# A spectral layer and two 3x3 convolutions on eight cores: the modes formed in two parts by channels, the first slices of x loaded in pieces

## The chip, the cores and the metric

The kernel runs on the eight cores of one Trainium2 chip. Each core makes two of the sixteen output images and exchanges nothing with the others. The metric is device time in microseconds (us) of the slowest core. The profiled execution is shown on its slowest core, core 5, unless a row says otherwise.

## The reference, cut to what matters

The input x has 16 images, 64 channels, 128 rows and 128 columns. The first layer is spectral, the second a residual block:

```
# layer 0
x_ht   = hartley_2d(x)                         # over rows and columns
out_ht = zeros; out_ht[:, :, :20, :20] = mix(x_ht[:, :, :20, :20], w1)
#   mix: 0.5*(e(a,w) - e(an,wn) + e(a,wn) + e(an,w)), an and wn mirrored modes, e = einsum('bixy,ioxy->boxy')
y = hartley_2d(out_ht) / (128*128)
y = gaussian blur of y, radius 4, over images, channels, rows and columns, edges repeated
y = y * (|fftfreq(128)| <= 0.25)               # a mask over the columns
# layer 1
o = bn0(y); o = conv3x3(o, w1); o = prelu(bn1(o)); o = conv3x3(o, w2); o = bn2(o) + y
return prelu(o)
```

Only 20 x 20 modes of each image are kept. The blur over images makes each output image depend on four neighbours on either side, so a core with two images reads ten.

## The kernel before, in words

**The stage of x.** x comes as 32 slices (`NX`) of two channels and ten images each: 128 partitions are the rows of the image, the free dimension is (image, channel, column), 1,280 KB a slice. `ring` has five buffers for them (`XR`). SyncE (SP) issues all loads on one queue, in program order: the table `fwd`, `ident`, the slices, the normalisation parameters (`pcol`, `prow`), the table `f2tab`, ten pieces of the mixing weights (`wmix`) into the same ring, the convolution weights and constants. Before slice n it waits until slice n-5 has been read for the last time (`x_lo_ready`). Slices 0 to 27 are one DMA each; the last four come in two pieces, the very last in three (`X_PIECES`, `LAST_PIECES`).

Products of float32 are made from two shorter parts. For each piece of a slice ScalarE (ACT) copies `ring` to `x_hi` (L521), VectorE (DVE) subtracts to get `x_lo` (L778), and TensorE (PE) multiplies: 20 products of `x_hi` with the two parts of `fwd` (L1028) and 10 of `x_lo` with the first part (L1034), all summed in one bank, which gives 40 row functions of 2 images (80 partitions) by 256 columns. `x_hi` and `x_lo` have two buffers; PE's count of finished slices (`x_used`) lets ACT go on. Of slice n-1, ACT copies the sum to `rows_sb` (L510), PE turns it by two transposes, placed between the two groups of products of slice n (L1008), and DVE copies the result into `tbuf` (L768), with the columns of the image on the partitions and (function, image, channel) in the free dimension.

**The modes.** After the last slice PE forms the modes from `tbuf` and the table `f2_sb` (L1048): for each of 20 row modes and both functions one product, its weights all 2 x 64 (image, channel) columns of `tbuf`, its moving operand 92 columns of the table (`MODES_WIDE`; 21 are used). Nine outer row modes go to PSUM bank 5 and eleven inner ones to bank 6. A float32 product appears as two instructions in the profile, so this is 80 matmuls. ACT copies each bank into `hbuf` (L530 to L532 for the outer, L535 for the inner modes); then GpSimd (POOL) and DVE, each with half of the cases, add and subtract mirrored modes into `xx` (L304, L305): eight instructions each for the outer modes (`cut` 0) and eight for the inner. PE mixes the channels from `xx` and the weights in `ring` (L1065, 200 instructions), first with the outer part of `xx`.

**What stands beside it.** DVE computes variances (L728 to L731) ahead of the first sums, the refined square root (L745 to L748) between the two groups of sums, signs and coefficients behind them. ACT's square root (L526) is ahead of its copies of the modes. POOL waits for the last of the weights (`prep_in`) and splits the convolution weights (L452 to L468), which DVE (u_rest) and PE wait for (`w_split`) before the first convolution (L1147).

**The rest** (smoothing over channels L1089, inverse transform L1113, two convolutions with their transposes, stores) follows on PE in an order written out by hand; the diff leaves it as it is. `keep_busy` (L1016) issues products that nobody reads.

Of the kernel before, what the change touches and what calls it, by code (L numbers as in the profile page):

```python
# [13 lines left out]
B = IMAGES // CORES  # L14
# [21 lines left out]
HALVED = 4  # L36
# [9 lines left out]
MODES_WIDE, MIX_WIDE = 92, 112  # L46
# [20 lines left out]
MODES_BANK = (5, 6)  # L67

# [54 lines left out]

def z_bank(b, n):
    return (Z_BANK if b else Z_BANK_FIRST)[n]


def conv_seq_kernel(nc, x, wmix, wconv, pcol, prow, fwd, f2tab, cblur, ytab, lift, rowfun, ident, out):
    with ExitStack() as ctx:
# [28 lines left out]
        f2_sb = sb("f2_sb", [128, 2 * KE * KE + MODES_WIDE], stack=first)  # L158
        prow_sb = sb("prow_sb", [128, 5, 128], stack=first)
# [3 lines left out]
        tbuf = sb("tbuf", [128, NF, B, C], stack=first)  # L163
# [44 lines left out]
        late_in = [[sem(f"late_in{n}_{h}") for h in range(len(LAST_PIECES))] for n in range(HALVED)]  # L208
# [7 lines left out]
        modes_out = sem("modes_out")  # L216
        zeroed = sem("zeroed")
        pool_sums = sem("pool_sums")
# [63 lines left out]
        def x_pieces(n):  # L282


            for h, (i0, i1) in enumerate(LAST_PIECES if n == NX - 1 else X_PIECES):
                landed = (late_in[n - NX + HALVED][h], 16) if n >= NX - HALVED else (x_in[n % XR], 16 * (n // XR + 1))
                yield slice(i0 * XW, i1 * XW), XS * n + h + 1, landed

# [57 lines left out]
        def _(sp):  # L346
            def load(n):

                src = x[n] if n < NX else wmix[:, (n - NX) * XL:(n - NX + 1) * XL]
                if n < NX - HALVED:  # L350
# [5 lines left out]
                for h, (i0, i1) in enumerate(LAST_PIECES if n == NX - 1 else X_PIECES):  # L356
                    part = slice(i0 * XW, i1 * XW)
                    if h < XS:

                        sp.wait_ge(x_lo_ready, XS * (n - XR) + h + 1 + (h > 0 and n - XR == NX - 1))  # L360
                    landed = late_in[n - NX + HALVED][h] if n < NX else w_in[n % XR][h]
# [36 lines left out]
        def _(pool):  # L398

            for cut in range(2):  # L400
                pool.memset(xx[cut][:, :], 0.0)
# [35 lines left out]

            for cut in range(2):

                pool.wait_ge(modes_out, cut + 1)  # L440
# [63 lines left out]
        def _(act):  # L504
# [10 lines left out]
            for n in range(NX):  # L515
# [13 lines left out]
            act.wait_ge(modes_full, 1)  # L529
            act.activation(hbuf[:, 0:OUTER, :], bank[:, MODES_BANK[0], 0:OUTER * KE].rearrange("p (i j) -> p i j", j=KE), ACT.Copy)  # L530
            act.activation(hbuf[:, K:KE, :], bank[:, MODES_BANK[0], 0:KE].rearrange("p (i j) -> p i j", j=KE), ACT.Copy)
            act.activation(hbuf[:, KE - OUTER:K, :], bank[:, MODES_BANK[0], OUTER * KE:(2 * OUTER - 1) * KE].rearrange(  # L532
                "p (i j) -> p i j", j=KE), ACT.Copy).then_inc(modes_out, 1)
            act.wait_ge(modes_full, 2)
            act.activation(hbuf[:, OUTER:KE - OUTER, :], bank[:, MODES_BANK[1], 0:(KE - 2 * OUTER) * KE].rearrange(  # L535
                "p (i j) -> p i j", j=KE), ACT.Copy).then_inc(modes_out, 1)
# [178 lines left out]
        def _(dve):  # L715
# [50 lines left out]
            def take_turned(n):  # L766
                dve.wait_ge(turned, n + 1)
                dve.tensor_copy(tbuf[:, :, :, n * XC:(n + 1) * XC].rearrange("p f b c -> p c b f"),  # L768
# [14 lines left out]
            variances()  # L783
# [3 lines left out]
            for cut in range(2):  # L787

                dve.wait_ge(modes_out, cut + 1)
# [3 lines left out]
                if cut == 0:  # L793
                    refine_root()
# [199 lines left out]
        def _(pe):  # L994

            pe.wait_ge(fwd_hi_ready, 1)
            pe.wait_ge(fwd_lo_ready, 1)
            pe.wait_ge(ident_in, 16)  # L1000

            def turn_rows(n):

                pe.wait_ge(rows_ready, n + 1)
                if n >= 2:
# [11 lines left out]

            for n in range(NX):
                if n >= 2:
# [22 lines left out]
            pe.wait_ge(f2_in, 16)  # L1042
            pe.wait_ge(rows_out, NX)
            for bk, modes in zip(MODES_BANK, (OUTER_MODES, INNER_MODES)):
                for k, e in enumerate(modes):
                    for f in range(2):
                        at = (f * KE + e) * KE
                        last = pe.matmul(bank[:, bk, k * KE:k * KE + MODES_WIDE],  # L1048
                                         tbuf[:, f * K + e % K, :, :].rearrange("w b c -> w (b c)"),
                                         f2_sb[:, at:at + MODES_WIDE], start=f == 0, stop=f == 1)  # L1050
                last.then_inc(modes_full, 1)
# [250 lines left out]
def tables():  # L1302
# [22 lines left out]
    ca, sa = np.cos(ang * ke)[None, :, None], np.sin(ang * ke)[None, :, None]  # L1325
    f2 = np.stack([cw[:, None] - sa * cw1[:, None] - ca * sw1[:, None],
                   -sw[:, None] - ca * cw1[:, None] + sa * sw1[:, None]], 1)
# [94 lines left out]
```

## Time and profile before

| what | value |
|---|---|
| median of three runs | 337.62 us (337.57 to 337.77) |
| the profiled execution | 337.15 us, its span 335.6 us on the slowest core, 331.7 us on the fastest |
| PE matmul / weight load busy | 291.9 us (87%) / 282.3 us (84%) |
| DVE, ACT, POOL busy | 240.2 us (72%), 210.8 us (63%), 101.8 us (30%) |
| DMA | 59.70 MB, mean 178 GB/s; 331 to 347 GB/s in most of the first half |
| the chain that ended last | PE 50%, DMA 22%, DVE 10%, issue 5%, ACT 5%, POOL 3% |

The span is the time from the first to the last instruction of the program on the core; the time of the run is a little longer. The chain that ended last is followed back from the last instruction: at each step to what released it. An engine's busy share is a mean over stages that have different limits, so it has to be read stage by stage.

### The profile page before, as it was taken

The page shows a single profiled execution, that of the slowest core. Times are in us where ns is not written, and L with a number is a line of the kernel's source. Part 1 is how long each engine was busy: PE and PEld are TensorE (multiplying, and loading weights), DVE is VectorE, ACT ScalarE, POOL GpSimd, SP SyncE. Part 2 cuts the span into 40 slices and gives each one's busy share as a digit, 9 for nine tenths or more (in the row PEclk, how much of TensorE's full clock was granted, in tenths as well). Part 3 has the DMA queues.
Part 4 walks back from the last instruction along what each step waited for, and adds up shares of the span by engine and source line. Part 5 has one row for each costly group of instructions (what it writes and reads, how often), then busy time and mean ns, then how long its engine had stood idle before and what let it go on. Part 6 is the DMA issues. An engine that isn't in the chain of part 4 may idle for free.

```text
span 335.6 us, 6885 instructions; the slowest of 8 cores (331.7 to 335.6 us)
## 1 busy us (share of the span) xinstructions
PE 291.9 (87%) x2329; PEld 282.3 (84%) x2329; DVE 240.2 (72%) x358; ACT 210.8 (63%) x314; POOL 101.8 (30%) x121
## 2 busy tenths in 40 slices
PE   0499999998998999999999999999999999966700
PEld 0499999997998999899998798999999999966700
DVE  0378889887886888656555448998886888998510
ACT  2476766775775778110125568798998999974610
POOL 8000000000000000022884038476565457772300
PEclk9999999999999999999999999999999999978965
DMA  6999999999999999997000000000000005950097
GB/s 165 331 326 335 341 331 334 342 331 347 340 336 340 332 339 313 338 325 239 4 2 2 1 0 2 2 0 4 2 0 2 0 2 141 223 142 0 20 282 201
DMA packets 9514, 59.70 MB, mean 178 GB/s; under 512 B 1292, under 2 KB 2056, under 8 KB 4872
## 3 DMA queue, kind: packets, MB, share of 16 engines
q1 hardware_dynamic: 9320, 58.21, 54.2%
q10 hardware_dynamic: 160, 1.05, 1.2%
q8 instruction: 20, 0.33, 0.4%
q14 instruction: 14, 0.11, 0.1%
HBM read 50.87 MB, written 8.39 MB: 177 GB/s over the span
## 4 chain that ended last, share of the span: by engine, by line
PE 50%; DMA 22%; DVE 10%; issue 5%; ACT 5%; POOL 3%; POOLq 0%; SPq 0%; DVEq 0%; ACTq 0%
DMA ring<-in_x_dram 22%; PE bank L1206 12%; PE bank L1028 7%; PE bank L1065 7%; PE bank L1147 7%; DVE x_lo L778 5%; PE bank L1183 3%; PE bank L1113 3%; PE bank L1034 3%; PE bank L1048 3%; PE bank L1242 3%; ACT x_hi L521 2%; PE bank L1159 2%; DVE v_lo L890 1%; DVE mixed L815 1%
## 5 line engine op out<-in xcount | busy, mean ns | idle before, releaser
L778 DVE TENSOR_TENSOR x_lo<-ring,x_hi 128x1280 fp32r<-128x1280 f32 (+1 forms) x65 | 92.6, 1466 | 19.4 <-ACT x_hi L521 19.3
L521 ACT ACTIVATE x_hi<-ring 128x1280 fp32r<-128x1280 f32 (+1 forms) x65 | 78.3, 1249 | 38.7 <-DMA ring<-in_x_dram 38.7
L1028 PE MATMUL bank<-x_hi,fwd_split 128*80 128x256 f32 x640 | 82.9, 285 | 17.4 <-ACT x_hi L521 17.3
L1028 PEld LDWEIGHTS bank<-x_hi,fwd_split 128*80 128x80 f32 x640 | 77.4, 151 | 19.7 <-issue 19.5
L1206 PE MATMUL bank<-v_hi,w_hi 128*128 128x256 f32 x144 | 43.5, 302 | 6.0 <-DVE v_lo L890 3.1
L304 POOL TENSOR_TENSOR xx<-hbuf 64x40 f32<-64x40 f32 (+1 forms) x8 | 2.7, 338 | 141.2 <-ACT hbuf L532 138.3
L1034 PE MATMUL bank<-x_lo,fwd_split 128*80 128x256 f32 x320 | 44.6, 286 | 0.0
L1206 PE MATMUL bank<-v_hi,w_lo 128*128 128x256 f32 x144 | 41.5, 288 | 0.0
L1206 PE MATMUL bank<-v_lo,w_hi 128*128 128x256 f32 x144 | 41.4, 288 | 0.0
L632 ACT ACTIVATE obuf<-y,coef 64x256 f32<-64x256 f32 (+2 forms) x51 | 35.8, 702 | 4.2 <-DVE y L919 3.7
L1034 PEld LDWEIGHTS bank<-x_lo,fwd_split 128*80 128x80 f32 x320 | 37.7, 150 | 0.0
L1206 PEld LDWEIGHTS bank<-v_hi,w_hi 128*128 128x128 f32 x144 | 28.3, 197 | 6.9 <-issue 6.5
L413 POOL TENSOR_TENSOR v_f<-act_f 128x512 f32<-128x512 f32 x18 | 21.0, 1167 | 25.5 <-DVE act_f L875 25.5
L1206 PEld LDWEIGHTS bank<-v_lo,w_hi 128*128 128x128 f32 x144 | 28.4, 197 | 0.3
L1206 PEld LDWEIGHTS bank<-v_hi,w_lo 128*128 128x128 f32 x144 | 28.3, 196 | 0.0
L425 POOL TENSOR_TENSOR pq<-m 128x256 f32<-128x256 f32 x18 | 15.9, 882 | 38.6 <-ACT m L660 34.4
L890 DVE TENSOR_TENSOR v_lo<-v_f,v_hi 128x1024 fp32r<-128x1024 f32 x18 | 25.0, 1391 | 1.8 <-ACT v_hi L649 1.4
L875 DVE SCALAR_TENSOR_TENSOR act_f<-neg,coef,bank 128x512 f32<-128x512 f32 x18 | 13.4, 743 | 14.6 <-ACT neg L626 14.6
L1065 PE MATMUL bank<-xx,ring 128*128 128x112 f32 x200 | 22.5, 275 | 0.0
L1065 PEld LDWEIGHTS bank<-xx,ring 128*128 128x128 f32 x200 | 22.4, 192 | 0.0
L768 DVE COPY tbuf<-bank 128x160 f32<-128x160 f32 x32 | 14.5, 454 | 10.1 <-PE bank L1008 9.6
L649 ACT ACTIVATE v_hi<-v_f 128x1024 fp32r<-128x1024 f32 x18 | 19.1, 1062 | 2.3 <-PE bank L1242 1.6
(133 smaller groups left out, 504.8 us busy)
## 6 DMA issues: line engine op xcount, KB each, us to landing
ring<-in_x_dram SPq DMA_DIRECT2D x28, 1280.0 KB, 15.6
out_dram<-obuf SPq DMA_DIRECT2D x14, 512.0 KB, 5.8
ring<-in_wmix_dram SPq DMA_DIRECT2D x10, 640.0 KB, 18.2
ring<-in_x_dram SPq DMA_DIRECT2D x7, 640.0 KB, 14.4
out_dram<-obuf ACTq DMA_DIRECT2D x2, 512.0 KB, 10.1
w_f<-in_wconv_dram SPq DMA_DIRECT2D x1, 768.0 KB
f_sb<-in_f2tab_dram SPq DMA_DIRECT2D x1, 487.0 KB, 15.4
ring<-in_x_dram SPq DMA_DIRECT2D x1, 384.0 KB, 13.8
```

The source lines that it names most:

```text
L413: pool.tensor_tensor(v[:, :, 0:4:3, :], a[:, :, 0:N].rearrange("p e (h s) -> p e s h", s=2), a[:, :, 2:2 + N].rearrange("p e (h s) -> p e ...
L425: pool.tensor_tensor(pair_part(pq, ne, 0), m1, m2, ALU.add)
L521: act.activation(x_hi[:, n % 2, part], ring[:, n % XR, part], ACT.Copy).then_inc(x_hi_ready, 1)
L632: last = act.activation(dst, src, ACT.Copy, scale=sign)
L649: last = act.activation(v_hi[:, at:at + 4], v_f[:, (G * b + j) % AR], ACT.Copy)
L778: dve.tensor_tensor(x_lo[:, n % 2, part], ring[:, n % XR, part], x_hi[:, n % 2, part].bitcast(F32), ALU.subtract).then_inc(x_lo_ready, 1)
L890: last = dve.tensor_tensor(v_lo[:, at:at + 4], v_f[:, n % AR], v_hi[:, at:at + 4].bitcast(F32), ALU.subtract)
L1028: pe.matmul(full, fwd_split[:, t, i * NF:i * NF + BF], x_hi[:, n % 2, i * XW:(i + 1) * XW], start=i + t == 0, stop=False)
L1034: last = pe.matmul(full, fwd_split[:, 0, i * NF:i * NF + BF], x_lo[:, n % 2, i * XW:(i + 1) * XW], start=False, stop=i == BI - 1)
L1065: last = pe.matmul(flat[:, at:at + MIX_WIDE], ring[:, n % XR, m * 128:(m + 1) * 128], xx[cut][:, x_at:x_at + MIX_WIDE], start=True, stop=True)
L1147: last = pe.matmul(bank[:, z_bank(b, n), 0:12 * NP], w[:, 2 * kh + t, :], v[:, 12 * k + t:12 * k + t + 12, :], start=m == 0, stop=m == len ...
L1206: last = pe.matmul(dst, w[:, 2 * m + t, :], src, start=t == 0 and k == 0 and m == ms[0], stop=t == 1 and k == 2 and m == 2)
```

## The change

- The mode products are made in two parts of 32 channels: `tbuf` is laid out as (function, part, image, channel of the part), and a product has 64 weight columns and 48 moving columns in place of 128 and 92. Part 0 needs slices 0 to 15 only; its 20 row modes are formed two at a time ahead of slices 18 to 27. ACT copies part 0 out behind slices 23 (outer) and 29 (inner). Part 1 is formed after the last slice; ACT copies image 0 of it and DVE image 1.
- DVE's variances move behind the first group of sums, the refined root behind the second; ACT's square root moves behind its copies.
- Slice 0 is loaded in pieces of 3 and 7 images, slices 1 and 2 in two pieces of 5. `ident` is loaded behind slice 0; PE waits for it at the first transpose.
- The table `f2tab` shrinks from 487 KB to six vectors of 21 numbers for each partition, is loaded behind slice 3, and POOL makes the full table from it by eight products and sums.
- PE makes nine products of zeros (`WARM`), in two instructions each, ahead of its first real one, as soon as POOL has zeroed `xx[0]`.

The diff, cut to its core:

```diff
+FIRST_PIECES = ((0, 3), (3, 10))
+FIRST_HALVED, HALVED = 3, 4
+WARM = 9
-MODES_WIDE, MIX_WIDE = 92, 112
+MODES_WIDE, MIX_WIDE = 48, 112
+CH = C // 2
+MODES_EARLY = {n: (2 * (n - 18), 2 * (n - 18) + 1) for n in range(18, 28)}
+EARLY_OUT = {23: 0, 29: 1}
...
-        tbuf = sb("tbuf", [128, NF, B, C], stack=first)
+        tbuf = sb("tbuf", [128, NF, 2, B, CH], stack=first)
...
+        def modes_pieces(b, part, cut):
+            rows, src = slice(b * C + part * CH, b * C + (part + 1) * CH), bank[b * CH:(b + 1) * CH, MODES_BANK[cut]]
+            runs = ((OUTER, KE - OUTER, 0),) if cut else ((0, OUTER, 0), (K, KE, 0), (KE - OUTER, K, OUTER))
+            for i0, i1, k0 in runs:
+                yield hbuf[rows, i0:i1, :], src[:, k0 * KE:(k0 + i1 - i0) * KE].rearrange("p (i j) -> p i j", j=KE)
...
 SyncE:
             sp.dma_start(fwd_sb[:, :], fwd).then_inc(fwd_in, 16)
+            load(0)
             sp.dma_start(ident_sb[:, :], ident).then_inc(ident_in, 16)
-            for n in range(NX):
+            for n in range(1, NX):
                 load(n)
+                if n == FIRST_HALVED:
+                    sp.dma_start(f2_base[:, :, :], f2tab).then_inc(f2_in, 16)
...
-            sp.dma_start(f2_sb[:, :], f2tab).then_inc(f2_in, 16)
...
 GpSimd, ahead of the sums:
+            pool.memset(f2_sb[:, 2 * KE * KE:], 0.0)
+            pool.tensor_tensor(f2_part[:, 0], sa, cw1, ALU.mult)
+            link(pool.tensor_tensor(f2_part[:, 1], ca, sw1, ALU.mult))
+            link(pool.tensor_tensor(f2_part[:, 0], f2_part[:, 0], f2_part[:, 1], ALU.add))
...
 ScalarE, in the loop over slices:
+                if n in EARLY_OUT:
+                    act.wait_ge(modes_full, EARLY_OUT[n] + 1)
+                    for b in range(B):
+                        for dst, src in modes_pieces(b, 0, EARLY_OUT[n]):
+                            last = act.activation(dst, src, ACT.Copy)
+                    last.then_inc(early_modes_out, 1)
             take_rows(NX - 1)
+            for cut in range(2):
+                act.wait_ge(modes_full, cut + 3)
+                for dst, src in modes_pieces(0, 1, cut):
+                    last = act.activation(dst, src, ACT.Copy)
+                last.then_inc(modes_out[0], 1)
             act.wait_ge(inv_ready, 1)
             act.activation(root[:, :], inv[:, :], ACT.Sqrt).then_inc(root_ready, 1)
...
 VectorE, behind the last slice:
-            variances()
             dve.wait_ge(zeroed, 1)
             for cut in range(2):
-                dve.wait_ge(modes_out, cut + 1)
+                dve.wait_ge(modes_full, cut + 3)
+                for dst, src in modes_pieces(1, 1, cut):
+                    last = dve.tensor_copy(dst, src)
+                last.then_inc(modes_out[1], 1)
+                dve.wait_ge(modes_out[1], cut + 1)
+                dve.wait_ge(modes_out[0], cut + 1)
+                dve.wait_ge(early_modes_out, cut + 1)
                 for r in range(2):
                     last = sums_of_mirrored(dve, 1 - r, r, cut)
                 last.then_inc(dve_sums, 1)
                 if cut == 0:
-                    refine_root()
+                    variances()
+            refine_root()
...
 TensorE:
+            pe.wait_ge(xx_zeroed, 1)
+            for _ in range(WARM):
+                pe.matmul(bank[0:BF, SPARE_BANK, 0:XW], xx[0][:, 0:BF], xx[0][:, 0:XW], start=True, stop=True)
...
+            def form_modes(part, ks):
+                for at_k in ks:
+                    cut = int(at_k >= len(OUTER_MODES))
+                    k = at_k - cut * len(OUTER_MODES)
+                    e = (OUTER_MODES, INNER_MODES)[cut][k]
+                    for f in range(2):
+                        at = (f * KE + e) * KE
+                        last = pe.matmul(bank[0:B * CH, MODES_BANK[cut], k * KE:k * KE + MODES_WIDE],
+                                         tbuf[:, f * K + e % K, part].rearrange("w b c -> w (b c)"),
+                                         f2_sb[:, at:at + MODES_WIDE], start=f == 0, stop=f == 1)
+                    if at_k in (len(OUTER_MODES) - 1, K - 1):
+                        last.then_inc(modes_full, 1)
             for n in range(NX):
+                if n in MODES_EARLY:
+                    if n == 18:
+                        pe.wait_ge(f2_made, 1)
+                        pe.wait_ge(rows_out, 16)
+                    form_modes(0, MODES_EARLY[n])
...
             pe.wait_ge(rows_out, NX)
-            for bk, modes in zip(MODES_BANK, (OUTER_MODES, INNER_MODES)):
...
+            pe.wait_ge(early_modes_out, 2)
+            form_modes(1, range(K))
```

## Rows read from the trace of the kernel before

**Rows 1.** The page: busy tenths of the DMA engines in 40 slices of the span.

```profile
DMA  6999999999999999997000000000000005950097
```

**Rows 2.** The chain that ended last: start us, length us, what.

```profile
31.75 15.60 DMA ring<-in_x_dram
...
120.77 2.56 PE bank L1028 x20
```

**Rows 3.** Stretches: busy us (x instructions) of PE, PEld, DVE, ACT, POOL, clock, DMA, GB/s.

```profile
4.00:6.00 2.00, 0.00 (x0) 0.00 (x0) 0.00 (x0) 1.85 (x2) 2.00 (x3) 1.00 0.73 138
...
85.10:139.20 54.10, 52.24 (x449) 51.37 (x448) 45.24 (x43) 36.39 (x42) 0.00 (x0) 1.00 0.99 334
...
150.20:172.60 22.40, 22.40 (x202) 22.40 (x202) 12.92 (x70) 2.22 (x9) 13.59 (x19) 1.00 0.31 103
```

**Rows 4.** Timeline of PE, slices 17 to 31: start us, us, what.

```profile
81.33 2.55 PE L1028 MATMUL bank<-x_hi,fwd_split 128*80 128x256 f32 x20 [1.50 <-ACT x_hi L521]
...
85.04 2.51 PE L1028 MATMUL bank<-x_hi,fwd_split 128*80 128x256 f32 x20
...
88.72 2.52 PE L1028 MATMUL bank<-x_hi,fwd_split 128*80 128x256 f32 x20
...
139.20 0.85 PE L1016 MATMUL bank<-x_hi,fwd_split 128*80 128x512 f32 x3
```

**Rows 5.** Weight loads by line and shape: xcount | busy us, mean ns of one.

```profile
L1028 PEld LDWEIGHTS bank<-x_hi,fwd_split 128*80 128x80 f32 x640 | 77.4, 151 | 19.7 <-issue 19.5
...
L1048 PEld LDWEIGHTS bank<-f_sb,tbuf 128*128 128x128 f32 x80 | 9.0, 192 | 0.4 <-issue 0.4
```

**Rows 6.** Timeline of all engines from the modes to the mixing.

```profile
141.17 9.14 PE L1048 MATMUL bank<-f_sb,tbuf 128*128 128x92 f32 x80
...
142.34 1.78 DVE L731 RECIPROCAL inv<-var 128x259 f32<-128x259 f32 x1
...
145.49 0.26 ACT L530 ACTIVATE hbuf<-bank 128x105 f32<-128x105 f32 x1 [0.86 <-PE bank L1048]
...
146.11 0.29 POOL L304 TENSOR_TENSOR xx<-hbuf 64x40 f32<-64x40 f32 x1 [138.30 <-ACT hbuf L532]
...
148.12 0.27 POOL L305 TENSOR_TENSOR xx<-hbuf 64x40 f32<-64x40 f32 x1
...
150.15 22.51 PE L1065 MATMUL bank<-xx,ring 128*128 128x112 f32 x200
```

**Rows 7.** The same timeline, POOL's weight splitting and the first convolution.

```profile
160.05 0.45 POOL L452 TENSOR_TENSOR prow_sb<-prow_sb,root 128x128 f32<-128x128 f32 x1 [6.59 <-DMA rowfun_sb<-in_rowfun_dram]
...
175.79 2.35 POOL L468 TENSOR_TENSOR w_lo<-w_g,w_hi 128x1024 fp32r<-128x1024 f32 x1
...
185.50 0.46 PE L1147 MATMUL bank<-u_hi,w_hi 128*128 128x504 f32 x1 [0.75 <-DVE u_lo L864]
```

**Rows 8.** DVE's groups by line and shape, a copy out of PSUM.

```profile
L843 DVE COPY ring<-bank 128x384 f32<-128x384 f32 x2 | 1.1, 554 | 0.4 <-PE bank L1089 0.4
```

**Rows 9.** Timeline of DVE and of POOL, a DVE subtraction beside POOL and one alone.

```profile
224.25 1.76 DVE L890 TENSOR_TENSOR v_lo<-v_f,v_hi 128x1024 fp32r<-128x1024 f32 x1
...
242.18 1.21 DVE L890 TENSOR_TENSOR v_lo<-v_f,v_hi 128x1024 fp32r<-128x1024 f32 x1
...
224.90 1.72 POOL L426 TENSOR_TENSOR pq<-m 128x256 f32<-128x256 f32 x1
```

**Rows 10.** SyncE's issues at the start: start us, us, what.

```profile
1.53 0.40 SPq L365 DMA_DIRECT2D ident_sb<-in_ident_dram  x1
1.98 101.02 SPq L354 DMA_DIRECT2D ring<-in_x_dram  x28
```

**Rows 11.** A stretch of PE near the end: busy us (x instructions), granted clock, DMA.

```profile
297.50:300.80 3.30, 3.30 (x18) 0.50 0.38 114
```

**Rows 12.** PE on core 4: the start of slice 17 and of the modes.

```profile
80.24 1.02 PE L1028 MATMUL bank<-x_hi,fwd_split 128*80 128x256 f32 x7 [0.27 <-ACT x_hi L521]
...
138.79 2.44 PE L1048 MATMUL bank<-f_sb,tbuf 128*128 128x92 f32 x20
```

More of the change, by code:

```diff
@@ L119, with pieces_of, in_pieces, whole_until @@
 BUSY_ROWS, BUSY_TURNED, BUSY_SMOOTHED = 3, 3, 5
+def pieces_of(n):
+    return FIRST_PIECES if n == 0 else LAST_PIECES if n == NX - 1 else X_PIECES
+def in_pieces(n):
+    return n < FIRST_HALVED or NX - HALVED <= n < NX
+def whole_until(n):
+    return sum(not in_pieces(m) for m in range(n % XR, n + 1, XR))
 def z_bank(b, n):
@@ L158, in conv_seq_kernel @@
         f2_sb = sb("f2_sb", [128, 2 * KE * KE + MODES_WIDE], stack=first)
+        f2_base = sb("f2_base", [128, 6, KE], stack=first)
+        f2_part = sb("f2_part", [128, 2, KE, KE], stack=first)
         prow_sb = sb("prow_sb", [128, 5, 128], stack=first)
@@ L207, in conv_seq_kernel @@
         x_in = [sem(f"x_in{s}") for s in range(XR)]
-        late_in = [[sem(f"late_in{n}_{h}") for h in range(len(LAST_PIECES))] for n in range(HALVED)]
+        piece_in = {n: [sem(f"piece_in{n}_{h}") for h in range(len(pieces_of(n)))] for n in range(NX) if in_pieces(n)}
         w_in = [[sem(f"w_in{s}_{h}") for h in range(XS)] for s in range(XR)]
@@ L215, in conv_seq_kernel @@
         modes_full = sem("modes_full")
-        modes_out = sem("modes_out")
+        modes_out = [sem(f"modes_out_{e}") for e in ("act", "dve")]
+        early_modes_out = sem("early_modes_out")
+        f2_made = sem("f2_made")
         zeroed = sem("zeroed")
+        xx_zeroed = sem("xx_zeroed")
         pool_sums = sem("pool_sums")
@@ L349, in load @@
                 src = x[n] if n < NX else wmix[:, (n - NX) * XL:(n - NX + 1) * XL]
-                if n < NX - HALVED:
+                if n < NX and not in_pieces(n):
                     if n >= XR:
@@ L355, in load @@
                     return
-                for h, (i0, i1) in enumerate(LAST_PIECES if n == NX - 1 else X_PIECES):
+                for h, (i0, i1) in enumerate(pieces_of(n)):
                     part = slice(i0 * XW, i1 * XW)
-                    if h < XS:
+                    if n >= XR and h < XS:
                         sp.wait_ge(x_lo_ready, XS * (n - XR) + h + 1 + (h > 0 and n - XR == NX - 1))
-                    landed = late_in[n - NX + HALVED][h] if n < NX else w_in[n % XR][h]
+                    landed = piece_in[n][h] if n < NX else w_in[n % XR][h]
                     sp.dma_start(ring[:, n % XR, part], src[:, part]).then_inc(landed, 16)
             sp.dma_start(fwd_sb[:, :], fwd).then_inc(fwd_in, 16)
+            load(0)
             sp.dma_start(ident_sb[:, :], ident).then_inc(ident_in, 16)
-            for n in range(NX):
+            for n in range(1, NX):
                 load(n)
+                if n == FIRST_HALVED:
+                    sp.dma_start(f2_base[:, :, :], f2tab).then_inc(f2_in, 16)
             for dst, src in ((pcol_sb[:, :], pcol), (prow_sb[:, :, :], prow)):
                 sp.dma_start(dst, src).then_inc(norm_in, 16)
-            sp.dma_start(f2_sb[:, :], f2tab).then_inc(f2_in, 16)
             for n in range(NX, NX + WCUT):
@@ L398, in _ @@
         def _(pool):
-            for cut in range(2):
-                pool.memset(xx[cut][:, :], 0.0)
+            pool.memset(xx[0][:, :], 0.0).then_inc(xx_zeroed, 1)
+            pool.memset(xx[1][:, :], 0.0)
             pool.memset(u[:, :, :], 0.0)
@@ L1038, in _ @@
             keep_busy(BUSY_TURNED)
-            pe.wait_ge(f2_in, 16)
             pe.wait_ge(rows_out, NX)
-            for bk, modes in zip(MODES_BANK, (OUTER_MODES, INNER_MODES)):
[L1045 to L1051, printed above, removed]
+            pe.wait_ge(early_modes_out, 2)
+            form_modes(1, range(K))
             for i in range(KH):
@@ L1324, in tables @@
     cw1, sw1 = np.cos(ang * (pos[:, None] + 1) * ke), np.sin(ang * (pos[:, None] + 1) * ke)
-    ca, sa = np.cos(ang * ke)[None, :, None], np.sin(ang * ke)[None, :, None]
-    f2 = np.stack([cw[:, None] - sa * cw1[:, None] - ca * sw1[:, None],
-                   -sw[:, None] - ca * cw1[:, None] + sa * sw1[:, None]], 1)
+    ones = np.ones((N, 1))
+    f2 = np.stack([cw, sw, cw1, sw1, ones * np.sin(ang * ke), ones * np.cos(ang * ke)], 1)
     cb = blur_matrix(C).T
```

32 lines of the change are left out of this document (17 added, 15 removed).

## The prediction, made before the changed kernel ran

> **What bounds the kernel now.** I read the page first, then the chain, then the stretches that the change touches. In the page the reader is to see that DMA is full from the second slice of the span to the eighteenth, that is, to about 155 us [rows 1]; the stretches give 0.99 of the DMA engines and 334 GB/s from 85 to 139 us [rows 3]. So x arrives at the rate of the memory. The chain agrees: through the stage of x it consists of transfers of 15.6 us each, from issue to landing [rows 2], which at some 3.9 us for a slice (1,280 KB at 334 GB/s) means four slices in the queue. A slice costs PE 88.72 - 85.04 = 3.68 us [rows 4], a little less than DMA needs, so PE catches up with every slice and waits for the next. The last such wait stands before slice 27, at 120.77 us in the chain [rows 2]; from there to 139.20 us PE itself is the chain. From the start of slice 17 at 81.33 us to the end of slice 31 at 139.20 us [rows 4] there are 57.87 us, of which 15 x 3.68 = 55.20 us are work. So PE has only 2.67 us of idle time there; this is the room that early products have.
>
> Behind x comes a serial stretch [rows 6]: the modes from 141.17 us, 80 instructions in 9.14 us, or 0.114 us each; mixing starts at 150.15 us, 8.98 us behind their start. The outer modes are out of PE after 36 of the 80 instructions, and ACT starts on them at 145.49, POOL on its sums at 146.11, its last ends at 148.12 + 0.27 = 148.39 us. That is before the last product; the products set the start of the mixing, not the sums.
>
> **The price of a narrow product.** The stream costs 0.114 us an instruction with 92 moving columns. A moving instruction of 256 columns costs 2.55/20 = 0.127 us [rows 4], 0.50 ns a column; with 92 columns taken twice (float32) this is 0.092 us, less than was measured, so the weight load sets the pace. Loads take 192 ns with 128 columns and 151 ns with 80 [rows 5]: 41/48 = 0.85 ns a column. 64 columns fewer make 0.114 - 0.055 = 0.059 us. Lower bound: the moving side alone, 2 x 48 x 0.50 = 0.048 us, below the load. Upper bound: no gain at all, 0.114 us, if what costs is the pair of instructions and not its columns. I take t = 0.058 us, nearest to the two rows on loads.
>
> The Trainium skill ("TensorE: Matmul & The Clock Gate", "LDWEIGHTS") has a load cost in proportion to its columns at 1.2 columns a nanosecond, which agrees with the 0.85 ns above; but the same page ("Wait — 56ns, not 53.3ns?") knows a floor of about 62 ns per matmul from the sequencer when decoding is not done in hardware, and no row here shows a stream short enough to see it. By that floor the sum below would give 0.5 us less gain.
>
> **Part 0, ahead of slices 18 to 27.** 80 instructions, eight ahead of each slice, and some 0.03 us for each of ten changes of stream (estimate: a few per cent of a slice's 3.68 us would show): 80 x 0.058 + 0.3 = 4.94 us. PE's room was 2.67 us. The slice with its products costs 3.68 + 0.49 = 4.17 us, more than DMA's 3.9, so PE waits no more from slice 18 on and ends 4.94 - 2.67 = 2.27 us late. The modes of part 1 start at 141.17 + 2.27 = 143.44 us. PE being late does not stop the loads: a ring buffer comes free when DVE has read it, and four slices are queued.
>
> ACT's copies of part 0 are six instructions behind slice 23 and two behind 29. The three outer ones of before and the hand-over to POOL take 145.49 to 146.11, 0.62 us [rows 6], so twice that at most, 1.2 us, and less for the two. ACT is busy 36.39 of 54.10 us [rows 3] and has more than 1 us free in a slice: nothing. Uncovered, they would cost up to 1.9 us.
>
> **Part 1, behind x.** Outer modes: 36 x 0.058 = 2.09 us. Then, as before: 0.2 us until ACT sees them (145.49 less 141.17 + 36 x 0.114), the copies and the hand-over to POOL, which took 0.62 us on ACT, POOL's eight sums 146.11 to 148.39 = 2.28 us, and about 0.1 us until PE starts. DVE copies its image in parallel with ACT; 384 columns take it 0.554 us [rows 8], so 210 in three pieces as long as ACT, give or take 0.1; I take 0.69 with the hand-over. Together 2.09 + 0.2 + 0.69 + 2.28 + 0.1 = 5.36 us. The 80 products are done at 4.64 us: now the sums come last, and PE stands idle for 0.7 us. Mixing starts at 143.44 + 5.36 = 148.80 us, 1.35 us earlier than before.
>
> **What moves with it.** The variances go between DVE's groups of sums, which delays the inner sums by some 3.2 us (1.78 for the reciprocal [rows 6], the rest an estimate for five small operations), to some 11 us behind the start of the modes; mixing needs them after 4 of 10 rows, 0.4 x 22.5 = 9 us behind its own start, that is 14.4 us behind the modes: hidden, by 3 us. Root, signs and coefficients then end 15 us behind the modes and push DVE's first `mixed` sums by some 4 us, which it makes up before the last of them: DVE was busy 12.92 of the 22.40 us of the mixing [rows 3]. POOL's weight splitting waits for the last weights at 160.05 us and ends at 178.14 us; the first convolution starts at 185.50 us [rows 7]. With 422 KB less in the queue (1.26 us at 334 GB/s) it ends near 177, and the convolution wants it at 184: hidden by 7 us. So the 1.35 us go through to the end.
>
> **The start.** x is full of DMA time, so an earlier first product is worth nothing by itself: neither the pieces of slices 0 to 2 nor the products on zeros move slice 17. What counts is the queue. Slice 0 is issued at 1.53 instead of 1.98 us [rows 10], up to 0.45 us of gain; the new table adds 64.5 KB to the queue ahead of slice 4, 0.19 us at 334 GB/s or 0.47 us at the 138 GB/s of the stretch in which `ident` was moved [rows 3]. Between -0.26 and +0.47 us: I take 0.
>
> POOL's table: eight operations on 441 elements, by 2.35 us for 1,024 [rows 7] about 1.0 us each, around 24 to 40 us. Their cover is PE's waits up to slice 17. They are not free for DVE: a subtraction of 1,024 elements took 1.21 us alone and 1.76 us beside POOL's sums, of which one took 1.72 us [rows 9]. Eight times 0.55 us is 4.4 us; DVE's idle time and that of PE take most of it before slice 17. I take 0; the bound is POOL's whole 8 us on DVE less what ten slices give back (10 x 0.25 us), 5.5 us.
>
> The Trainium skill ("SBUF — State Buffer", "Who interferes with whom") says that a DVE instruction with two inputs in SBUF and a GpSimd one that reads SBUF exclude each other. The trace agrees, 1.76 against 1.21 us. It speaks against making the table on POOL beside `x_lo`, and is rival 2.
>
> **The sum.** 8.98 - 5.36 - 2.27 = 1.35 us. The profiled execution, 337.15 us with a span of 335.6, becomes 335.8; the median of the runs is 0.47 us above it, so 337.62 - 1.35 = 336.3 us. The gain falls by 0.116 us for each nanosecond of t (80 early ones and the 36 outer ones) and is gone at t = 0.070 us. With t from 0.052 to 0.064 us and the start's -0.26 to +0.47, the likeliest case itself reaches from 335.3 to 337.4.
>
> **Rivals.**
> 1. *Narrow products are not cheap enough.* At 0.080 us the early ones cost 6.7 - 2.67 = 4.03 us and the late ones 80 x 0.080 + 0.1 = 6.5 us: 8.98 - 6.5 - 4.03 = -1.55, 339.2 us, slower. At 0.114 us it is 344.1. For it: no product with 64 weight columns stands in the trace. Against it: 151 and 192 ns. It decides from t = 0.070 us.
> 2. *POOL's table holds DVE up* and PE is still late at slice 17. With 2 us not made up, 338.3 us, slower; it decides from 1.35 us. For it [rows 9]; against it the 1.50 us that PE waited right before slice 17 [rows 4].
> 3. *The room is smaller.* On core 4 slice 17 starts at 80.24 and the modes at 138.79 us [rows 12]; with the same 1.97 us between, its room is 138.79 - 1.97 - 80.24 - 55.2 = 1.38 us, and it would gain only 0.06 us. It is not the slowest core, but where the slowest is like it, the gain is 0.1 to 0.6: about 337.3 us.
> 4. *The clock falls* in the narrow products or in the idle 0.7 us ahead of the mixing. Near the end the granted clock was 0.50, that is 1.2 GHz, for 3.3 us [rows 11]; half the work of such a stretch is 1.65 us lost, 337.9 us. Against it: it was 1.00 from 85 to 139 us, with 1.86 us of PE's waits in it [rows 3].
> 5. *More:* t near 0.048 us and the full gain of the start: 1.35 + 1.16 + 0.26 = 2.8, 334.8 us.
>
> **How the numbers follow.** Within 0.2% means 0.68 us, about what can be told from no change here. The likeliest case has 0.58 (0.52 of it faster by more than that, 0.06 within), rival 1 0.10 (0.08 slower, 0.02 within), rival 2 0.07 (0.05 slower, 0.02 within), rival 3 0.14 (0.03 faster, 0.11 within), rival 4 0.05 (within), rival 5 0.06 (faster). Faster 0.61, same 0.26, slower 0.13. The range goes from 334.9 to 338.3 us; rival 1 and the far ends of 2 and 5 are left out.
>
> **What would show it.** Mode instructions of 0.055 to 0.062 us; no PE wait from slice 18 on, and the modes 2 us later than before; ACT and DVE copies ending together, PE idle some 0.7 us before the mixing, which starts 5.2 to 5.6 us behind the modes. Wrong it is if the mode instructions take 0.070 us or more, if PE is late at slice 17, if PE still waits for x behind slice 18, or if something behind the mixing does not move with it.

## The result: slower by 0.7%, and the profile after

The changed kernel takes 339.78 us (median of five runs, 338.85 to 340.44) against 337.57 us of the kernel before on the same chip (five runs, 337.00 to 337.77): a ratio of 1.007, 95% interval 1.0051 to 1.0090. The forecast was 336.3 us, with 338.3 us as the upper end. The prediction was wrong, in sign too. Ratios, here and below, go by the undisturbed runs alone, while a median takes in all runs, also those in which some cores ran at a lower clock.

The stages of the slowest core (core 5 before, core 4 after; us, the first two rows from the start of the span):

| stage | before | after | change | forecast |
|---|---|---|---|---|
| slice 17 starts | 81.33 | 81.13 | -0.20 | 0 |
| late modes start | 141.17 | 145.93 | +4.76 | +2.27 |
| from there to the mixing | 8.98 | 5.41 | -3.57 | -3.62 |
| mixing to first convolution | 35.35 | 36.54 | +1.19 | 0 |
| from there to the end | 150.12 | 150.36 | +0.24 | 0 |
| span | 335.62 | 338.24 | +2.62 | -1.35 |

Two terms carry the miss of 3.97 us: 2.49 us ahead of the late modes, 1.19 us behind the mixing. What was to be gained is there, 3.57 us. The table sets two different cores side by side; in the mean of the eight cores the late modes start 5.6 us later and the span is 3.0 us longer.

**The late modes** came out as forecast. A timeline of the changed kernel on core 4 (start us, us, engine, line, what; in brackets the idle time before it and what ended it):

```profile
145.93 4.83 PE L1093 MATMUL bank<-f_sb,tbuf 128*64 128x48 f32 x80
148.29 0.44 ACT L590 ACTIVATE hbuf<-bank 32x105 f32<-32x105 f32 x3 [3.75 <-PE bank L1093]
148.30 0.51 DVE L847 COPY hbuf<-bank 32x105 f32<-32x105 f32 x3 [2.63 <-PE bank L1093]
...
150.71 0.27 POOL L340 TENSOR_TENSOR xx<-hbuf 64x40 f32<-64x40 f32 x1
...
151.34 22.56 PE L1145 MATMUL bank<-xx,ring 128*128 128x112 f32 x200 [0.58 <-POOL xx L340]
```

Where 80 instructions took 9.14 us [rows 6] they take 4.83 us; ACT and DVE copy side by side, POOL's last sum ends at 150.98 us, and PE stands idle for 0.58 us (0.7 forecast).

**The early modes** cost more than their instructions. PE and its weight loads around one group, slice 19 of the changed kernel:

```profile
85.54 2.59 PE L1115 MATMUL bank<-x_hi,fwd_split 128*80 128x256 f32 x20
87.97 0.30 PE L1075 MATMUL bank<-ident_sb,rows_sb 80*128 80x80 f32 x2
88.06 1.38 PE L1121 MATMUL bank<-x_lo,fwd_split 128*80 128x256 f32 x10
89.37 0.67 PE L1093 MATMUL bank<-f_sb,tbuf 128*64 128x48 f32 x8
89.97 2.59 PE L1115 MATMUL bank<-x_hi,fwd_split 128*80 128x256 f32 x20
```

```profile
87.85 0.26 PEld L1075 LDWEIGHTS bank<-ident_sb,rows_sb 80*128 80x128 f32 x2
88.04 1.16 PEld L1121 LDWEIGHTS bank<-x_lo,fwd_split 128*80 128x80 f32 x10
89.37 0.54 PEld L1093 LDWEIGHTS bank<-f_sb,tbuf 128*64 128x64 f32 x8 [0.17 <-issue]
89.97 2.10 PEld L1115 LDWEIGHTS bank<-x_hi,fwd_split 128*80 128x80 f32 x18
```

From slice to slice it is 89.97 - 85.54 = 4.43 us, against 3.68 us without products [rows 4]: 0.75 us for a group, of which eight instructions of 0.058 us are 0.46. The other 0.29 us is the change of stream (from the products of x to those of the modes and back), taken at 0.03. The second fence shows where it comes about: the first load of 64 columns is recorded with its matmul, at 89.37 us, after 0.17 us without a load, and the first load of 80 behind it again with its matmul, at 89.97. Before, the loader goes over from `x_lo` to the next `x_hi` 0.12 us ahead of the matmul (which starts at 88.72 [rows 4]) and without a gap:

```profile
87.46 1.17 PEld L1034 LDWEIGHTS bank<-x_lo,fwd_split 128*80 128x80 f32 x10
88.60 1.45 PEld L1028 LDWEIGHTS bank<-x_hi,fwd_split 128*80 128x80 f32 x12
```

In the changed kernel PE has no idle time left in the slices that carry products (stretch, its length, busy us and instructions of PE, PEld, DVE, ACT, POOL, granted clock, DMA share, GB/s):

```profile
81.10:129.80 48.70, 48.70 (x439) 46.40 (x439) 36.45 (x34) 32.35 (x42) 0.00 (x0) 1.00 0.99 338
```

Ten groups cost 7.5 us; less the 2.67 us of room that the prediction had read, that is 4.8 us. Slice 17 starts 0.20 us earlier and 0.12 us are lost behind slice 31, which gives the 4.76 us measured.

**Behind the mixing** DVE's coefficients and POOL's splitting of the weights fall into the same stretch. The changed kernel, core 4:

```profile
159.88 0.45 DVE L810 TENSOR_TENSOR coef<-root,pcol_sb 128x3 f32<-128x3 f32 x1 [0.17 <-DVE prow_sb L795]
...
160.45 1.82 POOL L507 TENSOR_TENSOR w_f<-w_f,prow_sb 128x768 f32<-128x768 f32 x1
...
160.69 1.59 DVE L812 TENSOR_TENSOR coef<-pcol_sb,coef 128x3 f32<-128x3 f32 x1
...
162.71 0.82 POOL L520 CAST w_hi<-w_f 128x768 fp32r<-128x768 f32 x1 [0.45 <-POOL w_f L507]
162.78 0.77 DVE L818 TENSOR_SCALAR u<-u,coef 128x2 f32<-128x2 f32 x1 [0.17 <-DVE coef L814]
...
163.68 1.80 POOL L521 TENSOR_TENSOR w_lo<-w_f,w_hi 128x768 fp32r<-128x768 f32 x1
163.73 1.78 DVE L819 TENSOR_SCALAR yr<-yr,coef 128x2 f32<-128x2 f32 x1
```

and the same DVE operations before, core 5:

```profile
154.34 0.16 DVE L755 TENSOR_TENSOR coef<-pcol_sb,coef 128x3 f32<-128x3 f32 x1
...
155.41 0.22 DVE L762 TENSOR_SCALAR yr<-yr,coef 128x2 f32<-128x2 f32 x1
155.54 0.15 DVE L815 TENSOR_TENSOR mixed<-bank,diff 64x4 f32<-64x4 f32 x1
```

Operations on two or three elements of a partition last until the POOL instruction beside them is done: each of the three slow ones ends within 0.03 us of it (162.28 and 162.27, 163.55 and 163.53, 165.51 and 165.48). The four raised durations together are 3.8 us above those of undisturbed ones. The first `mixed` sum starts 14.2 us behind the mixing instead of 5.4, DVE then works without a pause, and PE waits at the smoothing (timelines of DVE and of PE):

```profile
165.57 13.46 DVE L878 TENSOR_TENSOR mixed<-bank,diff 64x4 f32<-64x4 f32 x66
...
175.55 4.53 PE L1169 MATMUL bank<-cblur_sb,mixed 128*128 128x128 f32 x38 [1.66 <-DVE mixed L878]
```

It was so on six of the eight cores. On cores 2 and 5 fewer operations are held up, by about 2 us in all, the smoothing is at most 0.3 us late, and the first convolution starts 35.7 us behind the mixing instead of 36.5. Before, POOL's splitting was released by the last weights [rows 7], more than 4 us after DVE had finished its coefficients. With the modes 4.8 us later and the coefficients moved further back, POOL is released by DVE's signs, and starts in the middle of them.

### The profile page after: what moved, and what is told of

Read it like the earlier page. It is cut to its first block, busy times and chain, and to the rows that moved or that the text cites. A ratio compares the mean times of both kernels' runs of the same rounds, so it can differ in the third digit from the quotient of the medians.

```text
span 338.2 us, 7124 instructions; the slowest of 8 cores (334.2 to 338.2 us)
## 1 busy us (share of the span) xinstructions
PE 299.8 (89%) x2427; PEld 285.2 (84%) x2427; DVE 248.3 (73%) x362; ACT 212.9 (63%) x322; POOL 115.1 (34%) x130
## 4 chain that ended last, share of the span: by engine, by line
PE 57%; DMA 12%; DVE 12%; issue 6%; ACT 4%; POOL 3%; DVEq 0%; POOLq 0%; SPq 0%; ACTq 0%
PE bank L1115 15%; DMA ring<-in_x_dram 12%; PE bank L1286 11%; PE bank L1121 7%; PE bank L1227 7%; PE bank L1263 3%; DVE mixed L878 3%; PE bank L1193 3%; PE bank L1322 3%; PE bank L1093 2%; DVE x_lo L835 2%; PE bank L1239 2%; PE bank L1169 1%; ACT x_hi L574 1%; DVE v_lo L953 1%
## 5 line engine op out<-in xcount | busy, mean ns | idle before, releaser
L835 DVE TENSOR_TENSOR x_lo<-ring,x_hi 128x1280 fp32r<-128x1280 f32 (+2 forms) x65 | 96.9, 1528 | 11.4 <-ACT x_hi L574 11.3
L574 ACT ACTIVATE x_hi<-ring 128x1280 fp32r<-128x1280 f32 (+2 forms) x65 | 78.3, 1249 | 26.9 <-DMA ring<-in_x_dram 26.7
L1115 PEld LDWEIGHTS bank<-x_hi,fwd_split 128*80 128x80 f32 x640 | 75.5, 148 | 7.6 <-issue 6.9
L563 ACT ACTIVATE rows_sb<-bank 80x256 f32<-80x256 f32 x32 | 11.9, 372 | 22.0 <-PE bank L1121 21.7
```

Source lines behind the costliest of these rows:

```text
L574: act.activation(x_hi[:, n % 2, part], ring[:, n % XR, part], ACT.Copy).then_inc(x_hi_ready, 1)
L835: dve.tensor_tensor(x_lo[:, n % 2, part], ring[:, n % XR, part], x_hi[:, n % 2, part].bitcast(F32), ALU.subtract).then_inc(x_lo_ready, 1)
L1115: pe.matmul(full, fwd_split[:, t, i * NF:i * NF + BF], x_hi[:, n % 2, i * XW:(i + 1) * XW], start=i + t == 0, stop=False)
```

## The experiments

Theory: two costs that the prediction didn't have, A the change of stream on PE, C the collision of DVE's coefficients with POOL's splitting. Rival for A: the early products are dear by themselves, or for their data type. Rivals for the rest: DVE's order, POOL's table, the clock. The kernels ran on three other chips, each with the kernel before beside them (medians 339.74, 339.10 and 339.14 us); the ratios are to that.

**One group, and twenty.**

```diff
-MODES_EARLY = {n: (2 * (n - 18), 2 * (n - 18) + 1) for n in range(18, 28)}
+MODES_EARLY = {18: tuple(range(20))}
```

> The changed kernel with all 20 early modes formed in one group ahead of slice 18, not two at a time ahead of ten slices. Theory A (the change of stream costs, about 0.28 us for a group in the trace, because the weight load of 64 columns does not run ahead of the product before it): nine groups fewer, 9 x 0.27 = 2.4 us less PE time in the stage of x, the modes of part 1 start near 142.8 us on the mean core and the time is 337.4 us. Rival B (a narrow product costs 0.09 us wherever it stands among the products of x): 80 products cost the same 7.5 us and the time stays at 339.8 us.

Measured: 337.67 us, ratio 0.9949 (0.9929 to 0.9968), that is 335.9 us on the scale of the first chip, less than theory A alone had it (337.4). The same 80 instructions in one group:

```profile
81.55 2.55 PE L1115 MATMUL bank<-x_hi,fwd_split 128*80 128x256 f32 x20 [0.19 <-ACT x_hi L574]
...
85.34 4.87 PE L1093 MATMUL bank<-f_sb,tbuf 128*64 128x48 f32 x80
90.13 2.11 PE L1115 MATMUL bank<-x_hi,fwd_split 128*80 128x256 f32 x16
```

They add 90.13 - 81.55 - 3.68 = 4.90 us, 80 x 0.058 + 0.26. From slice 17 to the late modes it is 143.78 - 81.55 = 62.2 us instead of 64.8: nine changes less are 2.6 us less. DVE is done with its coefficients before POOL starts (159.6 and 160.73 us, POOL released by a DMA), and the smoothing isn't late. So both costs shrink here, and with them nearly gone the kernel is 0.5% faster than the one before, where 0.4% were forecast (336.3 of 337.6 us). The kernel before was profiled on the first chip only, so that where the gain lies can't be read stage by stage.

```diff
-                    form_modes(0, MODES_EARLY[n])
+                    form_modes(0, MODES_EARLY[n][:1])
...
+                    if i == BI // 2 and n in MODES_EARLY:
+                        form_modes(0, MODES_EARLY[n][1:])
```

> The changed kernel with the early modes in twenty groups of four instructions, one mode ahead of a slice and one in the middle of its last ten products. Theory A (each change of stream costs): ten groups more, 2.5 to 2.8 us more, 342.4 us; a slice with modes then takes 4.7 us of PE in place of 4.43. Rival B (the products cost, not the changes): the slice stays at 4.43 us and the time at 339.8 us.

Measured: 344.28 us, ratio 1.0139 (1.0086 to 1.0193). A slice is 96.43 - 91.72 = 4.71 us, 0.28 us more than with one group in it:

```profile
91.72 2.59 PE L1115 MATMUL bank<-x_hi,fwd_split 128*80 128x256 f32 x20
...
94.97 0.43 PE L1093 MATMUL bank<-f_sb,tbuf 128*64 128x48 f32 x4
...
96.07 0.43 PE L1093 MATMUL bank<-f_sb,tbuf 128*64 128x48 f32 x4
96.43 2.59 PE L1115 MATMUL bank<-x_hi,fwd_split 128*80 128x256 f32 x20
```

With one, ten and twenty groups of the same instructions the price of a group stays at 0.26 to 0.29 us. A stands; products that are dear by themselves would cost the same in all three.

**Groups with 80 weight columns.** Sixteen columns of zeros are added to part 0 of `tbuf`; ten groups, as in the changed kernel.

```diff
-        tbuf = sb("tbuf", [128, NF, 2, B, CH], stack=first)
+        tbuf = sb("tbuf", [128, NF, 2, B * CH + 16], stack=first)
...
+                        cols = B * CH + 16 * (1 - part)
```

> The changed kernel in which the early products, still in ten groups, load 80 weight columns in place of 64, the last 16 of them zeros that nobody reads; the products of part 1 keep 64. Theory A1 (a load of 64 columns can't run ahead of a running product of 80 columns, and the reverse; 80 beside 80 can): the gap of some 0.09 us at both ends of a group goes, one instruction takes 0.068 us by its load, a slice with modes takes 3.68 + 8 x 0.068 + 0.03 = 4.25 us in place of 4.43 and the modes of part 1 start 1.7 us earlier: 338.1 us. Rival A2 (what costs is the change between the two float32 types of the operands): the gaps stay, a slice takes 4.5 us, the time is 340.6 us.

Measured: 338.14 us, ratio 0.9984 (0.9960 to 1.0008). Its PE and its weight loads:

```profile
94.31 2.57 PE L1118 MATMUL bank<-x_hi,fwd_split 128*80 128x256 f32 x20
...
98.03 0.71 PE L1095 MATMUL bank<-f_sb,tbuf 128*80 128x48 f32 x8
98.56 2.56 PE L1118 MATMUL bank<-x_hi,fwd_split 128*80 128x256 f32 x20
```

```profile
96.79 1.16 PEld L1124 LDWEIGHTS bank<-x_lo,fwd_split 128*80 128x80 f32 x10
97.91 0.69 PEld L1095 LDWEIGHTS bank<-f_sb,tbuf 128*80 128x80 f32 x8
98.53 1.52 PEld L1118 LDWEIGHTS bank<-x_hi,fwd_split 128*80 128x80 f32 x13
```

The slice is 4.25 us, though every load has more columns. The loads follow one another without a gap, ahead of their matmuls again (97.91 and 98.03 us). So it is not the stream, nor its data type, which is unchanged, but the 64 columns among products of 80. The smoothing is on time here too, on all eight cores. Not every other width costs this: in each slice two transposes with 128 columns stand between products of 80, and in the changed kernel their load starts 0.12 us ahead of them (87.85 and 87.97 us). The load of `x_lo` behind them comes only with its own product (88.04 and 88.06 us), yet that is a mere 0.09 us after the transposes began. What sets the 64 columns apart isn't settled by these runs. The Trainium skill ("TensorE: Matmul & The Clock Gate", "Step-by-step: what each phase is for") says that PE pulls weight loads ahead of running products when they go to the array's background buffer or their row groups do not conflict. By that rule the change would have been free, as I had taken it; the trace agrees for 80 beside 80 columns and not for 64 beside 80, with the 0.29 us above.

**POOL waits for the coefficients**, and the changed kernel beside it for comparison.

```diff
             pool.wait_ge(signs_ready, 2)
+            pool.wait_ge(coef_ready, 1)
```

> The changed kernel, in which POOL waits for DVE's coefficients before it splits the convolution weights. Theory C (POOL's two-input instructions hold up DVE's small ones there, 3.8 us in all, and this makes the channel sums late): the coefficients take 0.15 to 0.25 us each again, the first sums of the mixing start 3 to 4 us earlier, PE's wait of 1.66 us ahead of the smoothing goes, POOL ends 1.8 us later and still ahead of the convolution: 338.3 us. Rival D (DVE's list is too long behind the modes whatever POOL does): PE's wait stays over 1 us and the time at 339.8 us. Rival E: POOL's later end makes the convolution wait, 340 us or more.

> The changed kernel itself, unchanged, beside the other runs of this call, so that their times stand against it on one chip: ratio 1.007 to the kernel before, as measured with it first.

Measured: 340.50 us, ratio 1.0026 (0.9999 to 1.0053), against 342.12 us, ratio 1.0077 (1.0050 to 1.0105), for the changed kernel on another chip. The intervals just meet; it is the trace that shows the cause. DVE's operations are short again, the smoothing follows the mixing at once, and the first convolution starts 35.67 us behind it, on all eight cores:

```profile
160.25 0.16 DVE L813 TENSOR_TENSOR coef<-pcol_sb,coef 128x3 f32<-128x3 f32 x1
...
161.59 4.62 DVE L879 TENSOR_TENSOR mixed<-bank,diff 64x4 f32<-64x4 f32 x23
```

```profile
161.70 0.46 POOL L505 TENSOR_TENSOR prow_sb<-prow_sb,root 128x128 f32<-128x128 f32 x1 [4.73 <-DVE coef L822]
```

```profile
178.15 0.91 PE L1170 MATMUL bank<-cblur_sb,mixed 128*128 128x128 f32 x6 [0.82 <-DVE mixed L879]
```

C stands: the stall of 1.66 us goes, and 0.87 us of it up to the convolution. It is not more, because the last six products of the smoothing now wait 0.82 us for DVE, as they did in the kernel before; in the changed kernel all 38 ran in one piece, late. POOL's splitting starts 1.85 us later, and nothing waits for it. The other 0.32 us of the 1.19 stay, here and in the single group, where nothing collides: PE waits 1.02 us for `u_lo` ahead of the first convolution instead of 0.75 us [rows 7], and no run shows why. In the changed kernel's second measurement four of eight cores have the late smoothing.

**The order undone.** Variances, square root and refined root in their places of before; measured twice.

```diff
...
             take_turned(NX - 1)
+            variances()
...
                 if cut == 0:
-                    variances()
-            refine_root()
+                    refine_root()
```

> The changed kernel with variances, square root and refined root in the places of the kernel before, the rest of the change kept. Theory C (the late coefficients run into POOL's splitting of the weights): the coefficients end 2 to 3 us earlier, ahead of POOL's first long instruction, none of them takes over 0.3 us, and PE's wait ahead of the smoothing goes; the variances now stand ahead of the copies and mixing starts 6.4 to 6.7 us behind the modes in place of 5.41: together 339.8 us, no change. Rival D (the list is too long wherever its parts stand): mixing starts later and the wait stays, 341 us.

> The changed kernel with variances, ScalarE's square root and the refined root in their places of before, measured again. Theory K1 (the longer idle time of TensorE ahead of the mixing, about 1.9 us beside 0.6 us, brings the clock down at its start): 342 to 346 us again, with 0.5 granted at the start of the mixing on several cores, and slower than the kernel before by 1 to 2%. Theory K2 (the 346.01 us were an accident of one execution): 339 to 341 us, mixing 22.3 us long on all cores.

Measured: 346.01 us in the single run, where 339.8 were expected, then 344.36 us, ratio 1.0126 (1.0070 to 1.0181). The coefficients are short on nearly all lines and the smoothing follows the mixing at once; yet beside the twenty groups it is the slowest version. The mixing on cores 3 and 7 in the second measurement,

```profile
153.16 22.56 PE L1144 MATMUL bank<-xx,ring 128*128 128x112 f32 x200 [1.83 <-POOL xx L340]
```

```profile
154.04 25.67 PE L1144 MATMUL bank<-xx,ring 128*128 128x112 f32 x200 [1.82 <-POOL xx L340]
```

and stretches of core 7 before, in and behind the low clock (columns as above):

```profile
152.20:154.00 1.80, 0.02 (x1) 0.00 (x0) 1.61 (x7) 0.35 (x1) 1.34 (x5) 0.93 0.89 306
154.00:160.50 6.50, 6.46 (x30) 6.49 (x31) 5.14 (x24) 0.00 (x0) 2.25 (x8) 0.50 0.56 181
160.60:179.00 18.40, 18.40 (x167) 18.40 (x166) 9.26 (x50) 1.85 (x8) 15.71 (x15) 1.00 0.01 2
```

With the variances ahead of its copies DVE is late with the sums, PE stands idle for 1.8 us ahead of the mixing, and on five of eight cores, in both measurements, the granted clock is 0.50, that is 1.2 GHz, as the mixing starts: 30 of its instructions take 6.50 us on core 7 (200 take 22.5 us at 2.4 GHz). The mixing is 1.6 to 3.1 us longer there. On three cores with the same idle time it isn't, so the idle time alone does not decide it, and K1 is shown only in part; K2 falls. The changed kernel idles 0.58 us at that place, and its clock was 1.00 through the mixing. So the moved order, which makes the collision possible, also keeps this idle time short.

**The start alone**, with the modes as before; measured twice.

```diff
-MODES_WIDE, MIX_WIDE = 48, 112
+MODES_WIDE, MIX_WIDE = 92, 112
...
-                    form_modes(0, MODES_EARLY[n])
```

> The kernel before with the change of the start alone: first slices in pieces, the identity table behind slice 0, products on zeros, the small table behind slice 3 and POOL making the full one; the modes stay in one part, 92 columns wide, behind x. As predicted: no change, 337.6 us within 0.5; DVE is late by 2 to 4 us around slice 6 beside POOL, and made up by slice 17. Rival: x arrives later or DVE is not made up, slice 17 starts 1 us or more later, 338.6 us or more.

> The kernel before with the edits of the start and GpSimd's table alone, measured again: theory S0: 0.998 to 1.002 of the kernel before; theory S1: 0.995 to 0.998.

Measured: ratios 0.9966 (0.9932 to 1.0000) and 0.9980 (0.9957 to 1.0002). It does no harm, POOL's table included; a gain of 0.2 to 0.3% is likely and not shown.

**The outer modes alone early.** Nine outer row modes of part 0 in one group ahead of slice 17; behind x the outer ones of part 1, then the inner ones of all channels with 128 weight and 92 moving columns; variances and root as before.

```diff
-MODES_EARLY = {n: (2 * (n - 18), 2 * (n - 18) + 1) for n in range(18, 28)}
+MODES_EARLY = {17: tuple(range(9))}
...
-            form_modes(1, range(K))
+            form_modes(1, range(len(OUTER_MODES)))
+            for k, e in enumerate(INNER_MODES):
...
```

> A version from what the runs show: only the nine outer row modes of part 0 are formed early, 36 instructions in one group ahead of slice 17, so that they fit into PE's idle time; behind x come the outer modes of part 1 with 64 columns, then the inner modes of all channels at once with 128 columns and 92 moving ones; variances and root in DVE's list stand where they stood in the kernel before. By theory A the early group costs 36 x 0.058 + 0.28 = 2.4 us, about the room of 2.2 to 2.8 us, so the modes start as in the kernel before or 0.3 us later; 36 x 0.058 + 44 x 0.112 = 7.0 us of products cover the sums, mixing starts 7.1 us behind the modes in place of 8.98, DVE's coefficients end ahead of POOL's splitting and PE doesn't wait ahead of the smoothing: 1.5 to 2 us less than the kernel before, ratio 0.995. If narrow products cost as much as in rival B, 1 us of it is lost; if the room is spent by slice 17, no gain.

> The version with only the outer modes of part 0 formed early, measured again: 0.994 of the kernel before, as on the other chip or run, 0.992 to 0.997. If the chip alone made it faster, 1.000.

> The version with only the outer modes of part 0 formed early, and the start as in the kernel before in what touches SyncE's queue and TensorE's first work (slices 0 to 2 whole, ident ahead of slice 0, no products on zeros); GpSimd still makes the table. Theory S0 (the start is worth nothing, since x is bound by DMA up to slice 17): within 0.3% of the same version with the new start on this chip. Theory S1 (the new start gives what the run with the start alone seemed to show, 0.3%): about 1 us slower than it, and slice 17 starts about 1 us later.

Measured: 337.23 us, ratio 0.9943 (0.9922 to 0.9965), and 337.33 us, 0.9935 (0.9911 to 0.9960); with the old start 337.65 us, 0.9964 (0.9938 to 0.9991). PE of the first, core 4:

```profile
81.11 2.30 PE L1098 MATMUL bank<-f_sb,tbuf 128*64 128x48 f32 x36
83.34 2.59 PE L1120 MATMUL bank<-x_hi,fwd_split 128*80 128x256 f32 x20
...
141.66 2.27 PE L1098 MATMUL bank<-f_sb,tbuf 128*64 128x48 f32 x36
143.86 5.15 PE L1140 MATMUL bank<-f_sb,tbuf 128*128 128x92 f32 x44
148.85 22.51 PE L1157 MATMUL bank<-xx,ring 128*128 128x112 f32 x200
```

The early group costs 2.23 us and fits into PE's room (on core 4 PE waits for x once more behind it, 0.51 us); the mixing starts 7.19 us behind the late modes, and PE has no idle time ahead of it, since POOL's sums now lie beside the inner products. It beats both kernels, by 0.6% the one before. Old and new start on the same chip lie 0.3% apart by the ratios and 0.1% by the medians, with overlapping intervals; slice 17 starts 0.64 us earlier with the new one (mean of the cores, 83.40 and 84.04 us). That is within the 0.3% of S0 and short of the 1 us of S1, so it stays open between them.

## Why the prediction was wrong, point by point

- *Bound and room.* The bound was right: slice 17 was on time, no wait for x came behind slice 18, and ACT's copies of part 0 held nothing up. The room of 2.67 us was core 5's. Read as rival 3 reads core 4, the rooms of the eight cores lie between 1.38 and 2.86 us, 2.2 us in the mean; the late modes came 5.6 us later in the mean, so that the groups' 7.5 us met about 1.9 us. Rival 3 was right in its row, but every core could be read, and I took the slowest.
- *Price of a narrow product.* Right: 0.058 us. The floor of about 62 ns that was cited from the Trainium skill ("TensorE: Matmul & The Clock Gate", "Wait — 56ns, not 53.3ns?") for decoding outside the hardware isn't seen: 4.83 us for 80 are 60 ns with the last one's tail, and 58 ns from start to start (4.87 us for 80 less 0.67 for 8, over 72). Rival 1 did not come; its 344.1 us at 0.114 us should have been 344.6 by its own formula.
- *A change of stream: the step that failed.* The 0.03 us ("a few per cent of a slice's 3.68 us would show") was worked out from no row; no row of before showed a load of 64 columns beside one of 80, so the term needed a bound from above. The nearest was there: the weight load of 151 ns [rows 5], uncovered at each end, gives 0.30 us a group, 3.0 us for ten, and a forecast of 1.35 us slower. It measured 0.29 us.
- *Part 1.* Right: 5.41 us against 5.36, in the order described, but the closeness is in part luck: POOL's sums took 2.03 us and not 2.28, and PE started 0.36 us behind them and not 0.1.
- *What moves with it: the second step that failed.* That DVE makes up some 4 us was right: in the single group the first `mixed` sum starts 10.4 us behind the mixing instead of 5.4, and the smoothing is on time. What failed is that nothing else was to delay DVE. I held the rule about DVE and POOL only against POOL's table and not against the splitting: by my own figures the coefficients were to end at 158.4 us (15 us behind the modes) and the splitting to start at 158.8 (160.05 less 1.26), with 0.4 us between them. The collision added 3.8 us, so that something behind the mixing did not move with it, the last of the prediction's signs of being wrong. The rule (the Trainium skill, "SBUF — State Buffer", "Who interferes with whom": a DVE instruction with two inputs in SBUF and a GpSimd one that reads SBUF exclude each other) agrees with 0.16 us that became 1.59. Without the collision DVE is done with the coefficients 15.8 us behind the modes (the single group: 159.6 - 143.8), and 15 were forecast.
- *POOL's table.* Right in the result, wrong in the size: its operations take about 1.0 us alone and 2.0 to 2.2 us beside `x_lo`, all eight from 23.46 to 37.82 us. Slice 17 still came on time: rival 2 did not come.

```profile
23.46 0.94 POOL L480 TENSOR_TENSOR f_part<-f_base 128x441 f32<-128x441 f32 x1
24.36 2.21 POOL L481 TENSOR_TENSOR f_part<-f_base 128x441 f32<-128x441 f32 x1
```

- *The start.* Taken at 0, with a gain of 0.26 us and a loss of 0.47 us as the ends; the runs point to a gain of 0.6 us or so and leave 0 possible.
- *The clock.* Rival 4 did not come in the changed kernel. A fall of the clock at that very place was seen with the order undone, after an idle time three times as long, on five of eight cores.

The two failed steps hang together: the modes' lateness is what moved DVE's coefficients into POOL's splitting. With one group, 0.26 us of the first is left and nothing of the second.

## What to carry to other kernels

Put small products with 64 weight columns that stand among products of 80 into one group, or pad them to the columns of their neighbours: here each group cost as much as five more of its products. For other widths a trace has to show it first, as the transposes with 128 columns did not cost that. When small operations of DVE are moved, look at what POOL does at the new place; an instruction on two elements of a partition can wait for one on 768. And where a stretch has a room of a few us, fill it only as far as it goes on the core with the least.

## What the runs showed of the hardware

- Between products with 80 weight columns a group with 64 costs 0.26 to 0.29 us above its own instructions; with 80 columns the loads run on without a gap, and the loads of transposes with 128 columns start 0.12 us ahead.
- A DVE operation on two elements took 1.78 us beside a POOL operation on 768, 0.22 us alone; beside POOL's cast of one input it took 0.77 us.
- After 1.8 us without PE work ahead of the mixing, the granted clock fell to 0.50 at its start on five of eight cores, for 3.4 or 6.5 us, and not on the other three; after 0.58 us it fell on none.
